# A recurrent time-mix layer and 16 routed experts on one core: the front, the receptance product and the hand-over to the experts in another order

## Chip, cores and metric

The kernel runs on one core of a Trainium2 chip. The metric is the time of one execution on the device in microseconds; the time given for a kernel is the median of its runs. Engine names are those of the profile: PE (matrix products), PEld (its weight loads), DVE, ACT, POOL, and SP, which here only issues DMAs.

## The reference, cut to what matters

```python
x = L0_attn_x                                  # 8 sequences of 512 tokens, 256 channels
xn = _layernorm(x)
# attention part, on xn
x = _ln(xn); xm = _mix(x)                      # each channel mixed with its neighbours in time
k = exp(minimum(xm @ Wk.T, 60)); v = xm @ Wv.T; r = xm @ Wr.T
y_t = (a + eu*k_t*v_t) / (b + eu*k_t); a = ed*a + k_t*v_t; b = ed*b + k_t     # over t
x = x + sigmoid(r) * y @ Wo.T
x = _ln(x); xm = _mix(x)
attn = x + sigmoid(xm @ Fr.T) * (square(relu(xm @ Fk.T)) @ Fv.T)
# expert part, on xn: each of 16 experts takes the 256 tokens with its largest logits
z = xn / rms(xn); logits = z @ router.T; probs = softmax(logits)
idx = top_k(logits.T, 256); gates = probs at idx
ffn = scatter_add(idx, gates * (gelu(z[idx] @ fc1.T) @ fc2.T)) / (sum of a token's gates)
out = L0_attn_x + attn + ffn
```

## The kernel before

The program is written by hand: each engine has its own list of instructions, and semaphores (`wait_ge`, `then_inc`) tie the lists together. An engine takes its list strictly in order, so the order of the code is the order of the work. Products are made in a split form: an operand is cut into a rounded high part and a low rest, and three products (high by high, high by low, low by high) are added.

**Front.** All 4096 tokens are normalised twice (the layer norm and the rms norm are folded into one scale and one offset per token, `stat` rows 8 and 9), in three batches: sequence 0, sequences 1 to 3, sequences 4 to 7. DVE takes the statistics (`bn`, L1041), POOL the two inverse square roots (`power1` L431, `power2` L436), DVE ends the scales (`scales`). DVE scales sequence 0 (L1111), ACT the other seven (`normalise`, L544). PE turns each sequence to channels (`stage_a`, L767), ACT copies it to `zT` (`channels`, L550), PE makes the router's logits (`logits`, L775), ACT adds the bias and sends them to memory (L559, L561). SP loads them back in another layout as `xsel` (L377) when all eight are stored. Beside that the attention part of sequence 0 is run to its second norm. `sign` (L1121 to L1128) on DVE needs `xsel` and a product on PE (`total`, L779), and starts a search by bits for each expert's threshold.

**Passes.** `one(b)`, b from 1 to 7, does the second half of sequence b-1 (`ffn`: Fr, Fk, Fv) together with the first half of sequence b from its value product on, and prepares sequence b+1. On PE the order in a pass is: `ffn(b-1)` with search totals between, `attention_out(b)` (Wo), the last two `hidden_out` (L811), then `key(b+1)`, `receptance(b+1)`, `x4_tokens(b-1)` (L884, L885), `z2_channels(b)` (L892), a search total, `value(b+1)`. `project` (L788, L789, then L793 for the low part of the input) makes the key, receptance, value and Fr products. In the same stretch DVE writes the output of sequence b-1 (`ffn_out`, L1241), mixes (`mix2`: L1266, L1150, L1152, L1153), ends a search step (`decide`: L1139, L1144) and runs the two scans of the keys (`scan_keys`, L1160); ACT makes z2 (`norm2`, L616), the mix inputs (L624, L625, L627), the tanh of the receptance (L599) and the high part of the mix (`xm2_high`, L584); POOL makes the low part (`low`, L445). `ffn(b)` starts with Fr, whose low part waits for POOL.

**Hand-over.** In pass 7 the thresholds are known. DVE writes one-hot lists of expert and place (L1335 to L1349), PE multiplies them (`tail_ids`, L921), DVE reduces the result to token numbers, which go to memory and come back as 32 rows (SP L397, L399), are transposed on PE (L848) and copied to `idx` (L1368). Then POOL gathers the rows of experts 0 and 1 (L497), PE turns them to channels (`rows_to_channels`, L984), and sequence 7's last sum (`x4_tokens`) stands between. The weights of expert 0 are loaded behind the token numbers (L401, L402).

**Experts.** 16 slots of two products (fc1, fc2) with gelu between, double buffered weights, gathers two experts ahead; POOL adds the gated rows to the output by scattered DMAs (L509), each expert's after all earlier ones have landed.

The order around the change is this, on PE after the search total of a pass, and on POOL at the very end:

```python
                if more:
                    key(b + 1)
                    receptance(b + 1)
                ...
                x4_tokens(b - 1, O_)
                z2_channels(b)
...
            scatter(E - 1, 1)
            pool.wait_ge(added, 2 * 16 * E)
```

Of the kernel before, what the change touches and what calls it, by code (L numbers as in the profile page):

```python
# [21 lines left out]
P = 128  # L22
NSEQ, T, C = 8, 512, 256
N = NSEQ * T
CC = C // P
# [24 lines left out]
NCONST = DIAG + 8  # L50


def build(nc, x, params, w_proj, w_fk, w_fv, router_w, router_b, fc1, fc1_b, fc2, fc2_b, const, bits_i, bits_f, out):
    rows = nc.dram_tensor("token_rows", (N, ROW), F32).ap()
    logit_rows = nc.dram_tensor("logit_rows", (NSEQ, E, T), F32).ap()
    index_rows = nc.dram_tensor("index_rows", (E, CAP), F32).ap()

    ctx = ExitStack()
    with ctx:
# [47 lines left out]

        wproj_h, wproj_l = (round_take(5 * CC * C).rearrange("p (w c o) -> p w c o", w=5, c=CC) for _ in range(2))
        wfk_h, wfk_l = (round_take(CC * H).rearrange("p (c o) -> p c o", c=CC) for _ in range(2))
        wfv = round_take(HF * C).bitcast(F32).rearrange("p (f o) -> p f o", f=HF)  # L110
        xm1_h, xm1_l, xm2_h, xm2_l, y_h, y_l = (round_take(CC * T).rearrange("p (c t) -> p c t", c=CC) for _ in range(6))

        taken[0] = 0
        w1_h, w1_l = ([round_take(CC * F).rearrange("p (c f) -> p c f", c=CC) for _ in range(2)] for _ in range(2))
        w2_h, w2_l = ([round_take(FF * C).rearrange("p (f d) -> p f d", f=FF) for _ in range(2)] for _ in range(2))
        xe_h, xe_l = ([round_take(CC * CAP).rearrange("p (c n) -> p c n", c=CC) for _ in range(2)] for _ in range(2))
# [53 lines left out]
        def zt_take(n):  # L170
# [4 lines left out]
        gt, eq, eqpre, mask, pre, pos = (zt_take(T) for _ in range(6))  # L175
        lt, ex, pt, mt = (zt_take(NT * E) for _ in range(4))
        pm = lt
        ph_i, pl_i = (zt_take(NT * E).bitcast(I32) for _ in range(2))
# [6 lines left out]
        idr = zt_take(P)[0:2 * E]  # L185
# [25 lines left out]
        params_in, weights_mixed = sem("params_in"), sem("weights_mixed")  # L211
# [34 lines left out]
        ids_ready, ids_stored, idr_in, idT_psum, idx_ready = (sem(n) for n in (  # L246
            "ids_ready", "ids_stored", "idr_in", "idT_psum", "idx_ready"))
# [98 lines left out]
        def _(sp):  # L346
# [8 lines left out]
            sp.dma_start(prm[:, :, :], params).then_inc(params_in, 16)  # L355
            load_x(0, 0)
# [5 lines left out]
            sp.dma_start(rw[:, :, :], router_w).then_inc(router_in, 16)  # L362
            sp.dma_start(rb[:, :], router_b).then_inc(router_in, 16)
            for b in range(NSEQ):
                sp.wait_ge(z_ready, b + 1)
                sp.dma_start(z_rows[b, :, :, 0:C], zst[b % 2]).then_inc(z_stored[b % 2], 16)
                if b == 0:
                    for i in range(4, NSEQ):
                        load_x(i, 3)
                    sp.dma_start(bit_i[:, :], bits_i).then_inc(router_in, 16)  # L370
# [25 lines left out]
            for g in range(2):  # L396
                sp.dma_start(ids_v[:, :, g, :], idf[:, g, :]).then_inc(ids_stored, 16)  # L397
# [26 lines left out]
        def _(pool):  # L424
# [13 lines left out]
            for g in range(2):  # L438
                power1(g)
                power2(g)  # L440
# [1041 lines left out]
```

## Time and profile before

| | |
|---|---|
| median of 3 runs (lowest, highest) | 669.47 us (669.04, 671.51) |
| the profiled execution | 670.96 us, span of its records 669.2 us |
| PE busy | 590.2 us, 88% of the span |
| DVE, ACT, POOL busy | 528.1, 352.1, 211.7 us |
| chain that ended last | PE 66%, DVE 16%, issue 6%, ACT 6% |

Four stages can be told apart in the profile's 40 slices: the front (to about 88 us), six equal passes (to about 370 us), the last pass with the hand-over (to about 466 us), and the experts with the last scatter. PE is busy in nine tenths or more of nearly every slice of the passes and of the experts, and in five to nine tenths of most slices of the front. A row of the timeline reads: start, duration, engine, line and operation, what is written and read, and in brackets how long the engine had been idle and what ended that.

### The profile page before, as it was taken

To read this page: it belongs to the slowest core of one execution; us is meant where nothing else is said; L and a number is where in the kernel's file an instruction comes from. 1 tells how busy PE (TensorE), PEld (TensorE's weight loads), DVE (VectorE), ACT (ScalarE), POOL (GpSimd) and SP (SyncE) were. 2 spreads that over 40 slices of the span, in tenths; PEclk is the share of its full clock that TensorE was granted. 3 is DMA by queue.
4 is the path that set the end of the run, shared out by engine and by line. 5 is a ranking of instruction groups with operands and counts; after the bars stand their busy time and mean duration, and the time that the engine had idled before them with its cause. 6 is when DMAs were issued, how large, how long until landed. Compare 5 with 4: busy or idle time off the path is not lost.

```text
span 669.2 us, 9942 instructions
## 1 busy us (share of the span) xinstructions
PE 590.2 (88%) x3311; PEld 463.4 (69%) x3311; DVE 528.1 (79%) x839; ACT 352.1 (53%) x572; POOL 211.7 (32%) x159
## 2 busy tenths in 40 slices
PE   0577889989999899899899996996999999999991
PEld 0342566756656666757667654665999999999991
DVE  4888289699698697796896998937788888888870
ACT  2388355355444453453553523426667777677750
POOL 1434221222113203203212212004266665666542
PEclk9989999999999999999999998999999999999997
DMA  6644300010000100100100101037486777878722
GB/s 218 223 152 132 95 31 0 1 64 1 32 31 0 63 0 0 63 0 0 63 0 0 63 1 63 1 110 270 175 266 190 257 226 203 280 198 252 225 24 31
DMA packets 36469, 66.99 MB, mean 100 GB/s; under 512 B 7744, under 2 KB 30560, under 8 KB 31840
## 3 DMA queue, kind: packets, MB, share of 16 engines
q1 hardware_dynamic: 29904, 56.76, 24.7%
q0 software_dynamic: 6144, 8.65, 7.2%
q10 hardware_dynamic: 400, 1.31, 0.7%
q8 instruction: 11, 0.18, 0.1%
q14 instruction: 10, 0.08, 0.0%
HBM read 52.54 MB, written 13.12 MB: 98 GB/s over the span
## 4 chain that ended last, share of the span: by engine, by line
PE 66%; DVE 16%; issue 6%; ACT 6%; DMA 2%; POOL 2%; SPq 1%; DVEq 0%; ACTq 0%; POOLq 0%
PE pair L811 12%; PE pair L260 12%; PE pair L262 11%; PE pair L261 11%; DVE arena L1160 4%; PE pair L793 2%; PE pair L788 2%; PE pair L789 2%; DVE arena L1176 1%; DMA zT<-in_x 1%; PE pair L775 1%; DVE arena L1170 1%; PE pair L876 1%; PE pair L870 1%; ACT arena L544 1%
## 5 line engine op out<-in xcount | busy, mean ns | idle before, releaser
L260 PE MATMUL pair<-rounded 128*128 128x256 f32 (+1 forms) x640 | 207.3, 324 | 0.0
L262 PE MATMUL pair<-rounded 128*128 128x256 f32 (+1 forms) x640 | 195.7, 306 | 0.0
L261 PE MATMUL pair<-rounded 128*128 128x256 f32 (+1 forms) x640 | 195.4, 305 | 0.0
L445 POOL TENSOR_TENSOR rounded<-arena,rounded 128x512 fp32r<-128x512 f32 (+1 forms) x44 | 71.9, 1647 | 274.2 <-DVE rounded L1205 157.4
L261 PEld LDWEIGHTS pair<-rounded 128*128 128x128 f32 x640 | 123.3, 193 | 8.1 <-issue 4.5
L260 PEld LDWEIGHTS pair<-rounded 128*128 128x128 f32 x640 | 123.3, 193 | 8.0 <-issue 4.5
L262 PEld LDWEIGHTS pair<-rounded 128*128 128x128 f32 x640 | 122.8, 192 | 5.5
L811 PE MATMUL pair<-h,rounded 128*128 128x512 f32 x256 | 119.0, 592 | 0.0
L608 ACT ACTIVATE h<-pair 128x512 f32<-128x512 f32 x64 | 38.2, 598 | 82.7 <-PE pair L262 81.9
L713 ACT ACTIVATE arena<-pair,arena 128x256 f32<-128x256 f32 x128 | 53.7, 471 | 49.4 <-PE pair L262 49.4
L811 PEld LDWEIGHTS pair<-h,rounded 128*128 128x128 f32 x256 | 47.7, 189 | 38.5 <-issue 34.6
L788 PE MATMUL pair<-rounded 128*128 128x512 f32 x128 | 57.9, 452 | 17.1 <-ACT rounded L584 13.7
L509 POOL DMA_INDIRECT y<-arena,idx_s x32 | 66.5, 2080 | 17.7 <-POOL idx_s L505 12.8
L789 PE MATMUL pair<-rounded 128*128 128x512 f32 x128 | 52.7, 412 | 0.0
L1195 DVE RECIPROCAL arena<-arena 128x1024 f32<-128x1024 f32 x8 | 52.4, 6548 | 0.1
L1160 DVE TENSOR_TENSOR_SCAN arena<-decay,arena 128x512 f32<-128x512 f32 x32 | 48.1, 1543 | 0.3
L788 PEld LDWEIGHTS pair<-rounded 128*128 128x128 f32 x128 | 25.2, 197 | 32.4 <-ACT rounded L584 17.8
L1384 DVE CAST rounded<-arena 128x512 fp32r<-128x512 f32 x64 | 28.5, 446 | 23.4 <-ACT arena L713 23.0
L1385 DVE TENSOR_TENSOR rounded<-arena,rounded 128x512 fp32r<-128x512 f32 x64 | 44.3, 693 | 2.2
L497 POOL DMA_INDIRECT arena<-token_rows,idx_g x32 | 39.4, 1232 | 17.8 <-POOL idx_g L493 12.9
L793 PE MATMUL pair<-rounded 128*128 128x512 f32 x128 | 36.8, 411 | 9.2 <-POOL rounded L445 9.2
L1389 DVE SCALAR_TENSOR_TENSOR rounded<-zT,prm,rounded 128x1024 fp32r<-128x1024 f32 x32 | 40.9, 1280 | 3.9 <-ACT rounded L694 3.4
(184 smaller groups left out, 958.1 us busy)
## 6 DMA issues: line engine op xcount, KB each, us to landing
zT<-in_fc SPq DMA_DIRECT2D x32, 1024.0 KB, 7.6
zT<-in_x SPq DMA_DIRECT2D x16, 256.0 KB, 4.4
token_rows<-arena SPq DMA_DIRECT2D x8, 512.0 KB, 3.0
arena<-in_x SPq DMA_DIRECT2D x8, 512.0 KB, 3.5
y<-arena SPq DMA_DIRECT2D x8, 512.0 KB, 2.9
arena<-in_fc_b SPq DMA_DIRECT2D x16, 128.0 KB, 4.1
arena<-in_w_proj SPq DMA_DIRECT2D x1, 1280.0 KB, 7.8
arena<-in_w_fk SPq DMA_DIRECT2D x1, 1024.0 KB, 6.6
```

Of the source, the lines that this page charges most:

```text
L260: nc.tensor.matmul(o, wh, xh, start=start, stop=False)
L261: nc.tensor.matmul(o, wh, xl, start=False, stop=False)
L262: return nc.tensor.matmul(o, wl, xh, start=False, stop=stop)
L445: G.tensor_tensor(lo, v, hi.bitcast(F32), ALU.subtract).then_inc(done, 1)
L509: G.indirect_dma_start(out=out, out_offset=bass.IndirectOffsetOnAxis(ap=idx_s[:, k, h:h + 1], axis=0), in_=yg[k][:, h, :], in_offset=None, ...
L713: last = A.activation(he[fp % 2][:, i, :], V_[:, fp % 2, i * CAP:(i + 1) * CAP], ACT.Gelu, bias=b1f[:, bass.ds(e * FF + 2 * fp + i, 1)])
L788: M.matmul(pair[:, m, :], wproj_h[:, w, c, o], x_h[:, c, :], start=(c == 0), stop=False)
L789: M.matmul(pair[:, m, :], wproj_l[:, w, c, o], x_h[:, c, :], start=False, stop=False)
L793: last = M.matmul(pair[:, m, :], wproj_h[:, w, c, m * P:(m + 1) * P], x_l[:, c, :], start=False, stop=(c == CC - 1))
L811: last = M.matmul(O_[:, m, :], wfv[:, f, m * P:(m + 1) * P], hr[f % 4][:, :], start=(f == 0), stop=(f == HF - 1))
L1160: ch.step(V.tensor_tensor_scan(state[:, c, 1:T + 1], decay[:, c:c + 1].to_broadcast([P, T]), v[:, c, :], 0.0, ALU.mult, ALU.add))
L1195: ch.step(V.reciprocal(den, den))
```

## The change

- **SP.** The router's weights and bias are loaded ahead of x instead of behind sequences 2 and 3. Expert 0's weights are loaded as soon as DVE has read the lists (`lists_read`), ahead of the gates; the token numbers no longer go through memory.
- **DVE, front.** The scales of sequence 0 no longer stand behind the statistics of sequence 2; those of sequences 2 and 3 and three weight splits come behind the first mix. The step that readies the third batch's second root stands ahead of the denominators. Sequence 6 is normalised by DVE. `mix2(0)` stands ahead of `clamp(1)` and `sign`.
- **POOL, front.** The roots of batches 1 and 2 stand behind the low part of the first mix.
- **PE and ACT, front.** `attention_out(0)` moves up, ahead of sequences 6 and 7; `z2_channels(0)` and `key(1)` then stand ahead of the last two logits, `value(1)` and `receptance(1)` behind them, and the search's first total last.
- **Passes.** `receptance(b+1)` moves behind `x4_tokens` and `z2_channels`; in the last pass `ffn_out` moves behind `mix2`.
- **Hand-over.** `tail_ids` is made group by group; a multiplication (`permuted`, `tail_permute`) replaces the way through memory. Expert 0's weight splits move up (ACT into sequence 7's `ffn`, DVE behind the indices), its rows are turned ahead of the last two `hidden_out`, and `x4_tokens(7)` goes into expert 0's slot. The split buffers are laid out anew, so that expert 0's do not cover what the last `ffn` reads.
- **End.** The last expert's final product is made half by half, and each half is added, gated and scattered by itself, with its index copy made ahead.

On PE in the steady part of a pass, from the end of the key product (L793 before, L820 now) to the value product; first before:

```order
L793 MATMUL pair<-rounded 128x512 x3
L788 MATMUL pair<-rounded 128x512 [waits xm1_ready,thf_ready]
...
L793 MATMUL pair<-rounded 128x512 [waits xm1_lo]
...
L884 MATMUL pair<-cst,arena 128x128 [waits x4_ready]
L885 MATMUL pair<-cst,arena 128x128
...
L892 MATMUL pair<-cst,arena 128x128 [waits z2_ready]
L892 MATMUL pair<-cst,arena 128x128 x7
L971 ISA [waits clamp_ready]
L779 MATMUL pair<-cnt,cst 128x1 [waits cnt_ready]
L788 MATMUL pair<-rounded 128x512 [waits xm1_ready,out_ready]
```

The same place in the change (L815, L816, L820 are `project`, L924 and L925 `x4_tokens`, L932 `z2_channels`, L806 `total`):

```order
L820 MATMUL pair<-rounded 128x512 x3
L924 MATMUL pair<-cst,arena 128x128 [waits x4_ready]
L925 MATMUL pair<-cst,arena 128x128
...
L932 MATMUL pair<-cst,arena 128x128 [waits z2_ready]
L932 MATMUL pair<-cst,arena 128x128 x7
L815 MATMUL pair<-rounded 128x512 [waits xm1_ready,thf_ready]
...
L820 MATMUL pair<-rounded 128x512 [waits xm1_lo]
...
L1019 ISA [waits clamp_ready]
L806 MATMUL pair<-cnt,cst 128x1 [waits cnt_ready]
L815 MATMUL pair<-rounded 128x512 [waits xm1_ready,out_ready]
```

The receptance product has gone from ahead of the two transposing steps to behind them.

On ACT at the end of the front, in the change (L556 `normalise`, L562 `channels`, L571 and L573 `logits`, L628 to L641 `norm2`, L606 `keys`, L611 the receptance's tanh):

```order
L556 ACTIVATE arena<-zT,stat 128x256 [waits z_stored1,zT_psum,scales_ready,z_ready]
...
L571 ACTIVATE h<-pair,rb 16x512 [waits lg_stored1,lg_psum]
...
L628 ACTIVATE arena<-pair,sm 128x256 [waits ln2_ready]
...
L638 ACTIVATE arena<-pair,prm 128x512 [waits xm1_ready,z_stored0,z2T_done]
...
L606 ACTIVATE arena<-arena 128x1024 [waits clamp_ready]
L571 ACTIVATE h<-pair,rb 16x512 [waits lg_stored0,lg_psum]
L573 DMA logit_rows<-h 16x512 [waits lg_ready]
L571 ACTIVATE h<-pair,rb 16x512 [waits lg_stored1,lg_psum]
L573 DMA logit_rows<-h 16x512 [waits lg_ready]
L611 ACTIVATE arena<-pair 128x1024 [waits y_ready,r_done]
```

Before, all eight logits stood ahead of `norm2`; now the last two stand behind it and behind the keys of sequence 1.

```diff
             sp.dma_start(prm[:, :, :], params).then_inc(params_in, 16)
+            sp.dma_start(rw[:, :, :], router_w).then_inc(router_in, 16)
+            sp.dma_start(rb[:, :], router_b).then_inc(router_in, 16)
             load_x(0, 0)
...
+            sp.wait_ge(lists_read, 1)
+            sp.dma_start(w1[0], fc1[0]).then_inc(w1_in[0], 16)
+            sp.dma_start(w2[0], fc2[0]).then_inc(w2_in[0], 16)
             sp.wait_ge(gates_ready, 1)
...
-            sp.wait_ge(ids_stored, 32)
-            sp.dma_start(idr, index_rows.rearrange("e (h n) -> (e h) n", n=P)).then_inc(idr_in, 16)
...
             xm1_low(0)
-            power1(2)
-            power2(2)
+            for g in range(1, 3):
+                power1(g)
+                power2(g)
...
-            scatter(E - 1, 1)
+            pool.wait_ge(added, 2 * 16 * (E - 2))
+            G.tensor_copy(idx_s[:, 1, :], idx[:, 2 * E - 2:2 * E]).then_inc(idx_s_ready, 1)
+            pool.wait_ge(idx_s_ready, E + 1)
+            pool.wait_ge(added, 2 * 16 * (E - 1))
+            for h in range(HALVES):
+                pool.wait_ge(yg_ready, E + h)
...
+            def first_weights(f):
+                if f == 4:
+                    for i in range(2):
+                        w1_high(0, 0, i)
+                    for i in range(2):
+                        w2_high(0, 0, i)
...
+            def tail_permute(g):
+                pe.wait_ge(perm_ready, g + 1)
+                M.matmul(V_[:, g, 256:272], perm[:, g, :, :].rearrange("p h l -> p (h l)"), cst[:, HALF:HALF + 16],
+                         start=True, stop=True).then_inc(idT_psum, 1)
...
-            for b in range(2, NSEQ):
+            for b in range(2, 6):
                 stage_a(b)
                 logits(b - 2)
             pe.wait_ge(proj_low, 5)
+            attention_out(0, 0)
+            for b in range(6, NSEQ):
+                stage_a(b)
+                logits(b - 2)
+            z2_channels(0)
+            pe.wait_ge(zT_ready, NSEQ)
+            key(1)
             logits(NSEQ - 2)
-            attention_out(0, 0)
             logits(NSEQ - 1)
-            key(1)
+            value(1)
             pe.wait_ge(lg_ready, NSEQ)
-            pe.wait_ge(th_ready, 1)
             receptance(1)
+            pe.wait_ge(clamp_ready, 2)
             pe.wait_ge(cnt_ready, 1)
-            total(O_[:, 0, 0:1]).then_inc(total_done, 1)
-            z2_channels(0)
-            pe.wait_ge(total_read, 1)
-            value(1)
+            total(K_[:, 1, 0:1]).then_inc(total_done, 1)
...
                 if more:
                     key(b + 1)
-                    receptance(b + 1)
                 else:
                     tail_tokens()
                 x4_tokens(b - 1, O_)
                 z2_channels(b)
                 if more:
+                    receptance(b + 1)
                     pe.wait_ge(clamp_ready, b + 2)
...
             def slot(e, k):
                 fc1_pair(e, k, 0)
-                if not first_of(e):
+                if first_of(e):
+                    x4_tokens(NSEQ - 1, R_)
+                else:
                     fc2_pair(e - 1, 1 - k, 2)
...
-            dve.wait_ge(x_in[2], 64)
-            bn(2)
+            router_weights()
             scales(0)
...
             mix1(1, 1)
+            normalise(6)
...
-                ffn_out(b - 1, O_)
+                if more:
+                    ffn_out(b - 1, O_)
                 mix2(b)
+                if not more:
+                    ffn_out(b - 1, O_)
...
+                V.tensor_tensor(perm[:, g, :, :], idf[:, g, :].unsqueeze(1).to_broadcast([P, 8, 16]),
+                                cst[:, EIGHTH:EIGHTH + 8].unsqueeze(2).to_broadcast([P, 8, 16]), ALU.mult).then_inc(perm_ready, 1)
```

## Rows read from the trace of the kernel before

**Rows 1.** Groups by line, passes 1 to 6 (88 to 370 us): busy, idle before.

```profile
L788 PE MATMUL pair<-rounded 128*128 128x512 f32 x96 | 41.9, 437 | 4.9 <-DVE arena L1241 2.5 <-ACT rounded L584 1.5
...
L793 PE MATMUL pair<-rounded 128*128 128x512 f32 x98 | 27.2, 398 | 6.1 <-POOL rounded L445 6.1
...
L779 PE MATMUL pair<-cnt,cst 128*128 128x1 f32 x60 | 9.0, 219 | 4.1 <-DVE junk L1131 4.1
```

**Rows 2.** Timeline of PE in one pass: start, us, engine, operation, idle before.

```profile
267.52 0.39 PE L788 MATMUL pair<-rounded 128*128 128x512 f32 x1
...
270.24 0.27 PE L884 MATMUL pair<-cst,arena 128*128 128x128 f32 x1
...
271.99 1.04 PE L892 MATMUL pair<-cst,arena 128*128 128x128 f32 x8
```

**Rows 3.** Timeline of ACT, POOL and DVE in the same pass.

```profile
264.95 1.22 DVE L1236 SCALAR_TENSOR_TENSOR arena<-arena,pair 128x1024 f32<-128x1024 f32 x1 [0.99 <-PE pair L811]
...
266.28 1.94 ACT L616 ACTIVATE arena<-pair,sm 128x256 f32<-128x256 f32 x4 [5.28 <-DVE sm L1255]
...
273.14 0.78 ACT L624 ACTIVATE arena<-pair,prm 128x512 f32<-128x512 f32 x1 [3.11 <-PE pair L892]
...
275.15 1.03 ACT L599 ACTIVATE arena<-pair 128x1024 f32<-128x1024 f32 x1
...
276.77 3.42 POOL L445 TENSOR_TENSOR rounded<-arena,rounded 128x512 fp32r<-128x512 f32 x2 [11.72 <-ACT rounded L584]
...
277.53 3.73 DVE L1160 TENSOR_TENSOR_SCAN arena<-decay,arena 128x512 f32<-128x512 f32 x2
```

**Rows 4.** Timeline of the front, all engines.

```profile
14.37 1.41 DVE L1041 BATCH_NORM_STATS2 gates<-zT 128x6 f32<-128x256 f32 x4 [5.29 <-DMA zT<-in_x]
...
16.21 1.38 DVE L1111 TENSOR_SCALAR arena<-zT,stat 128x256 f32<-128x256 f32 x4
...
64.18 1.22 DVE L1305 TENSOR_SCALAR arena<-arena 128x2048 f32<-128x2048 f32 x1
...
74.27 1.89 PE L775 MATMUL pair<-zT,rwn 128*16 128x512 f32 x4
...
78.54 0.33 SPq L377 DMA_DIRECT2D xsel<-logit_rows  x1
...
83.16 0.69 DVE L1121 TENSOR_SCALAR_CACHE_REDUCE junk<-xsel 128x512 bf16<-128x512 f32 x1
...
85.69 0.81 DVE L1266 TENSOR_SCALAR arena<-pair,gain,bias 128x512 f32<-128x512 f32 x1
...
89.30 4.45 DVE L1160 TENSOR_TENSOR_SCAN arena<-decay,arena 128x512 f32<-128x512 f32 x2
...
95.57 2.33 DVE L1160 TENSOR_TENSOR_SCAN arena<-decay,arena 128x512 f32<-128x512 f32 x2
```

**Rows 5.** DMA issues: what, queue, count, size, median us to landing.

```profile
token_rows<-arena SPq DMA_DIRECT2D x8, 512.0 KB, 3.0
```

**Rows 6.** Timeline of the hand-over, PE and DVE.

```profile
410.46 1.23 DVE L1241 TENSOR_TENSOR arena<-pair,arena 128x1024 f32<-128x1024 f32 x1
...
433.94 7.16 PE L921 MATMUL pair<-arena 128*128 128x256 bf16 x64 [0.59 <-DVE arena L1349]
...
450.51 3.70 PE L811 MATMUL pair<-h,rounded 128*128 128x512 f32 x8
...
450.69 0.19 DVE L1368 CAST idx<-pair 128x32 uint32<-128x32 f32 x1 [7.46 <-PE pair L848]
...
456.66 0.66 PE L984 MATMUL pair<-cst,arena 128*128 128x128 f32 x4 [2.45 <-DMA arena<-token_rows,idx_g]
...
465.50 0.97 PE L984 MATMUL pair<-cst,arena 128*128 128x128 f32 x4 [3.57 <-DMA arena<-token_rows,idx_g]
```

**Rows 7.** Busy time by stretch behind the second gather: PE, PEld, DVE, ACT, POOL, PEclk, DMA.

```profile
466.10:469.20 3.10, 3.10 (x17) 3.10 (x15) 0.98 (x1) 0.73 (x2) 0.00 (x0) 0.52 1.08 414
```

**Rows 8.** Timeline of POOL at the end.

```profile
657.88 1.55 POOL L509 DMA_INDIRECT y<-arena,idx_s  x1 [0.76 <-POOL idx_s L505]
```

More of the change, by code:

```diff
@@ L655, in _ @@
                 logits(b - 2)
+            xm1_high(1)
+            act.wait_ge(z_ready, 7)
+            normalise(7)
+            channels(6)
+            logits(4)
+            channels(7)
+            logits(5)
+            act.wait_ge(fv_halved, 1)
+            A.dma_start(wfv, raw_fv).then_inc(fv_placed, 16)
+            norm2(0, None)
+            xm2_high(0)
+            keys(1)
             logits(NSEQ - 2)
             logits(NSEQ - 1)
-            xm1_high(1)
-            act.wait_ge(fv_halved, 1)
-            A.dma_start(wfv, raw_fv).then_inc(fv_placed, 16)
-            norm2(0, 1)
             receptance(1)
-            xm2_high(0)
             for k in range(2):
@@ L741, in slot @@
                     w2_high(e + 1, 1 - k, 1)
[L743 to L745 removed]
+            def first_weights(f):
[4 more added lines that the diff above has]
+                        w2_high(0, 0, i)
+            ffn(NSEQ - 1, first_weights)
             rows_high(0, 0)
[L747 to L748 removed]
             A.activation(warm[:, :], prm[:, NORM_W, 0:1], ACT.Gelu)
@@ L935, in _ @@
             pe.wait_ge(rwn_ready, 1)
-            for b in range(2, NSEQ):
+            for b in range(2, 6):
                 stage_a(b)
@@ L1024, in slot @@
                 fc2_pair(e, k, 1)
-            rows_to_channels(0, 0)
-            x4_tokens(NSEQ - 1, R_)
             experts(pe, slot)
             fc2_pair(E - 1, 1, 2)
-            fc2_pair(E - 1, 1, 3)
+            pe.wait_ge(hel_ready, 4 * E)
+            for h in range(HALVES):
+                for i in range(2):
+                    last = fc2_product(1, 3, i, h)
+                last.then_inc(fc2_done, 1)
         @block.vector
@@ L1088, in scales, with normalise @@
                 tell(dve, V.scalar_tensor_tensor(stat[:, 9, s], stat[:, 0, s], -1.0, stat[:, 8, s], ALU.mult, ALU.mult), scales_ready, g + 1)
+            def normalise(b):
+                if b >= 2:
+                    dve.wait_ge(z_ready, b)
+                    dve.wait_ge(z_stored[b % 2], 16 * (b // 2))
+                    dve.wait_ge(zT_psum, b - 1)
+                for j in range(TT):
+                    t = b * TT + j
+                    ins = V.tensor_scalar(zst[b % 2][:, j, :], xz[:, j // 2, b, j % 2, :], stat[:, 8, t:t + 1],
+                                          stat[:, 9, t:t + 1], ALU.mult, ALU.add)
+                ins.then_inc(z_ready, 1)
             def proj_lows(lo, hi):
@@ L1419, in slot @@
                 split_hidden(e, 3)
+            permuted(0)
+            permuted(1)
+            indices(0)
             for c in range(CC):
                 w1_low(0, 0, c)
+            indices(1)
+            for half in range(2):
+                w2_low(0, 0, half)
             split_rows(0, 0)
-            w2_low(0, 0, 0)
+            ffn_end(NSEQ - 1)
             ffn_out(NSEQ - 1, R_)
             experts(dve, slot)
-            result(E - 1, 1)
+            for h in range(HALVES):
+                last_result(h)
 def kernel(**inputs):
```

172 lines of the change are left out of this document (96 added, 76 removed).

## The prediction

> **What bounds the kernel now.** I read the profile in this order. First its 40 slices: they give the four stages and show PE nearly full in the passes and the experts. There only a wait of PE itself can be won, so the next view is the groups by line of the six passes, with what ended PE's idle time [rows 1]. Three groups carry almost all of it: 4.9 us ahead of the first products of `project` (2.5 of them for `ffn_out`), 6.1 us ahead of the products with the low part (POOL's `low`), 4.1 us ahead of the search totals. That is 15.1 us, 2.5 in each pass. Then I followed one pass on the timeline, PE first [rows 2], then the three engines that PE waits for [rows 3]. Then the front, where PE waits often and the question is which chain ends last [rows 4, 5], the hand-over, where PE stands still twice [rows 6, 7], and POOL at the end [rows 8].
>
> The sum is made against the profiled execution, 670.96 us, which lies 1.5 above the median of the runs, 669.47.
>
> **The passes: receptance behind the transposing steps.** In the pass shown, receptance starts at 267.52 and `x4_tokens` at 270.24, so receptance is 2.72 long; `z2_channels` starts at 271.99, so `x4_tokens` is 1.75 long [rows 2]. In the change `x4_tokens` starts at 267.52 and `z2_channels` at 267.52 + 1.75 = 269.27. Are their inputs there? The sum that `x4_tokens` reads is done at 264.95 + 1.22 = 266.17, and ACT's `norm2` at 266.28 + 1.94 = 268.22 [rows 3]. So neither waits, and 1.05 us is left for the later one. All that hangs on `z2_channels` comes up to 2.72 earlier.
>
> What is late next? ACT's three passes over its result began at 273.14 and now begin at 270.42; the scans on DVE began 277.53 - 273.14 = 4.39 behind that, so now at 274.81. But ACT's tanh, which stood at 275.15 only because ACT was busy, now waits for receptance, which begins behind the eight products of `z2_channels` (at the pace of the sixteen of `x4_tokens`, 1.75 / 16 each, 0.87) and ends near 269.27 + 0.87 + 2.72 = 272.86; I add 0.3 until ACT may start, an estimate: 273.15, or 2.0 earlier. POOL's `low` began 276.77 - 275.15 = 1.62 behind the tanh, so now at 274.77 [rows 3]. The two arrive within 0.04 us of each other. This matters because they disturb one another: two scans took 2.33 us with no POOL beside them and 4.45 and 3.73 with it [rows 3, 4].
>
> If `low` starts first, it ends 3.4 later as before, so 2.0 earlier than before; the 0.42 for `ffn_out` (2.5 / 6), the 1.02 for `low` (6.1 / 6) and the 0.68 for the totals (4.1 / 6) all go [rows 1]: 2.1 a pass. If the scans start first, `low` is held back and I take back 0.8 of that, a little over half of the 1.4 by which the scans are longer beside `low` (3.73 - 2.33): 1.3 a pass. Both orders will occur; I take 1.7. In six passes that is **10.2** (7.8 to 12.6). Nothing is added in a pass: no instruction and no DMA is new, and the total stays behind `z2_channels`.
>
> The Trainium skill, page "SBUF — State Buffer", section "SBUF: two separate sides", states that the port pair shared by VectorE and GpSimd is an exclusive lock: whichever starts first has it for its whole instruction. The longer scans beside `low` agree with this; by that rule the passes would all give the one or all the other end, and its two times stand among the rivals.
>
> **The front.** DVE loses its wait of 5.29 us for sequence 2 [rows 4], but this is a gain for the first mix alone: the statistics of sequences 1 to 3 still come through DVE, now behind that mix. So the front's middle starts between 0 and 5.29 earlier; I take 1.3, near the lower end, since the next statistics fill the place. Now sequence 6 is normalised by DVE, behind the second mix. DVE came out of that mix at 64.18; 64.18 - 1.3 + 1.38 (one sequence's normalise on DVE) = 64.3 [rows 4]. Behind it sequence 7's on ACT, its turn on PE and the copy: I take 5.4 for the three (an estimate: ACT's four normalising steps at 0.5 each, its copy, a turn on PE), so that the last `channels` ends at about 69.7. Then one logits product (1.89), and `norm2` (1.94 in the pass), `z2_channels` (1.04) and `key(1)` (2.72, here taken as 3.2 with its waits), then the last two logits (2 x 1.89) [rows 2 to 4]: `xsel` is sent for at about 83.4, where it was 78.54. It lands 3.0 (the median of 512 KB from memory) to 4.6 us later (83.16 - 78.54) [rows 4, 5]: 86.4 to 88.0. `sign` needs 85.69 - 83.16 = 2.5, so the first pass's scans start between 88.9 and 90.5, where they started at 89.30; but `mix2` of sequence 0 no longer stands behind `sign`, POOL's `low` is over by then, and the scans take 2.33 and not 4.45 [rows 4]. They end at 91.2 to 92.8, before at 93.75. I take **1.5** (from 5 lost, if `xsel` is a whole 4.9 later and nothing is won, to 3 gained). The wait for `xsel` no longer holds up the mix, only the search.
>
> **The hand-over.** PE stands still 2.45 us ahead of the first turning of gathered rows and 3.57 ahead of the second [rows 6]. In the 3.10 us behind the second, PE ran at a granted clock of 0.52, the lower of the two levels (1.2 GHz), and did 3.10 x 0.48 = 1.5 us less work than at full clock [rows 7]; with no stop ahead of it this goes too. Together 7.5. Why the stops go: DVE stood still 7.46 us before it could make `idx` at 450.69 [rows 6], most of it for the way through memory; the two small products and multiplications instead are near 0.2 each, so `idx` comes some 7 us earlier (about 443.5), and both gathers with it. The first turning moves ahead of two `hidden_out`, 3.70 us of products that began at 450.51; its rows, wanted by PE at 450.5, would be there at 456.66 - 7.2 = 449.5, 1.0 us in hand. The second was reached at 465.50 - 3.57 = 461.93, now 2.45 sooner, 459.5; its rows come at 465.50 - 7.2 = 458.3, 1.2 in hand [rows 6]. Costs: `ffn_out` (1.23) moves behind `mix2`, directly ahead of the lists, where PE already waits 0.59 [rows 6]. DVE has the same to do in any case: 0 to 1.23, taken as 0.7; the permuting products 0.2. So 7.5 - 0.9 = **6.6**. Lower bound: the second stop stays with its lower clock, 2.45 - 0.9 = 1.5; upper 7.5. Expert 0's weights, loaded earlier, lie beside the last `ffn`, which reads nothing of memory, and cost nothing; if they take bandwidth from the gathers, the 1.0 and 1.2 in hand go first.
>
> **The end.** The copy and the 0.76 us behind it leave POOL's path, and one half is issued earlier, so up to 0.76 + 1.55 [rows 8]; but each scatter waits for the landing of those ahead. Between 0 and 2.3 I take **0.7**, about the wait for the copy.
>
> **Sum.** 1.5 + 10.2 + 6.6 + 0.7 = 19.0. Profiled execution 670.96 - 19.0 = 652.0; median 669.47 - 19.0 = **650.5**.
>
> **Rivals.**
> - **All passes fall on one side of the tie.** For it: the two starts differ by 0.04 us, and every pass repeats the same instructions. Against: the traced starts of one pass vary about as much. `low` first: 10.2 becomes 12.6, so 648.1; scans first: 7.8, so 652.9. Chance 0.2 together.
> - **The front loses.** `xsel` at 83.4 lands late, the search's first total holds PE ahead of the first pass, and -5 takes the place of +1.5: 657.0. For it: the two logits now stand behind the key [rows 4]. Against: the scans no longer share DVE with `low`. Chance 0.12.
> - **The passes give nothing.** Receptance's tanh stands ahead of the mix's high part on ACT. If the end of receptance, and with it the tanh, comes no earlier than before (275.15 rather than my 273.15), `low` is late as before, and only the front, the hand-over and the end are won: 669.47 - 8.8 = 660.7. Against: receptance's end moves by 1.75 + 0.87 and stays under 275.15 by 2. Chance 0.08.
> - **Slower.** Receptance was the cover under which `norm2` ended. If `norm2` (268.22 [rows 3]) comes so much later that `z2_channels` stops PE, each pass pays that stop: with 8.8 won elsewhere, a median over 672.8 needs -12.1 from the passes, 2.0 in each, and so `norm2` about 1.05 + 2.0 = 3.1 later than now. Nothing ahead of it on ACT moves. This case gives 673 and more. Chance 0.03.
>
> **How the numbers follow.** The forecast itself has a chance of 0.57. A measurement of this kernel can tell about 0.5%, 3.3 us, from no change. Forecast, tie, front and passes all lie more than 3.3 below 669.47: faster 0.94 (forecast 0.57, tie 0.2, front 0.12 and, of 0.08, 0.05, as some of that case lies with a hand-over at its lower bound, 665.8, and a lost front); same 0.03; slower 0.03. The range: upward, the front's rival at 657.0 and some 3 of the hand-over's lower bound, 660; downward, the passes at 12.6 (-2.4), the front at 3 (-1.5), the hand-over and the end at their upper bounds (-2.5 together, half of it likely): about 643. Left out are the last two rivals and corners of the first, less than 0.2.
>
> **What would show it.** In the changed kernel's groups of the passes, the wait for `low` should fall from 6.1 to 2 or less, that for `ffn_out` from 2.5 to 0; `z2_channels` should show no wait of its own for `norm2`. Scans and `low` should start within 0.2 us of each other. `xsel` should be issued near 83.4 and the first scans end before 93.7. At the hand-over the two turnings should show no wait and the stretch behind them full clock. It is wrong if PE waits for `norm2` in the passes, if the front's end moves later than now, or if `low`'s wait stays.

## The result, and the profile after

The changed kernel takes 654.71 us (median of 4 runs, 654.22 to 655.81); the kernel before, timed beside it, 669.90. The ratio is 0.9773, 95% interval 0.9749 to 0.9796: faster by 15.2 us, where 19.0 were forecast. The profiled execution of the change took 654.22 us, span 652.4.

To see where the time went, I cut both traces at the same product on PE: the first of Fk, directly behind Fr's low part, in every pass. Before, these start at 93.76, 140.67, ... 375.03 and 421.02; in the change at 95.65, 140.80, ... 365.05 and 410.87. With the last product (654.92 and 638.45) and the last issue of a scatter (659.74 and 642.81) this gives

| stretch | before | change | difference | forecast |
|---|---|---|---|---|
| start to the first Fk | 93.76 | 95.65 | +1.9 | -1.5 |
| six passes | 281.27 | 269.40 | -11.9 | -10.2 |
| last pass | 45.99 | 45.82 | -0.2 | |
| hand-over and experts | 233.90 | 227.58 | -6.3 | -6.6 |
| last product to the last scatter's issue | 4.82 | 4.36 | -0.5 | -0.7 |

The sum is -17.0, and the spans differ by 16.8. So three terms came out close to their size, and the front lost where a gain was forecast. The first Fk of one pass, before and in the change:

```profile
281.27 0.39 PE L260 MATMUL pair<-rounded 128*128 128x512 f32 x1
...
275.36 0.40 PE L268 MATMUL pair<-rounded 128*128 128x512 f32 x1
```

**The passes.** These are the groups by line of PE, 84 to 366 us, with busy time, mean duration, idle time ahead and what ended it; they answer to [rows 1].

```profile
L815 PE MATMUL pair<-rounded 128*128 128x512 f32 x108 | 46.0, 426 | 0.3 <-ACT arena L611 0.3
...
L820 PE MATMUL pair<-rounded 128*128 128x512 f32 x108 | 30.0, 399 | 2.1 <-POOL rounded L447 2.1
...
L806 PE MATMUL pair<-cnt,cst 128*128 128x1 f32 x62 | 9.3, 220 | 4.7 <-DVE junk L1184 4.2 <-DVE junk L1174 0.5
```

The wait for `ffn_out` is gone, that for the low part fell from 6.1 to 2.1, and the totals' wait stayed (4.1 before, 4.2 now; the 0.5 and the 0.3 are the front's last waits, at 92 to 93 us). The next rows are one pass on the timeline: PE, then POOL, then DVE; they answer to [rows 2, 3].

```profile
265.37 1.04 PE L932 MATMUL pair<-cst,arena 128*128 128x128 f32 x8
...
274.31 1.21 PE L820 MATMUL pair<-rounded 128*128 128x512 f32 x4 [0.34 <-POOL rounded L447]
...
270.82 3.44 POOL L447 TENSOR_TENSOR rounded<-arena,rounded 128x512 fp32r<-128x512 f32 x2 [9.67 <-ACT rounded L596]
...
270.92 4.42 DVE L1213 TENSOR_TENSOR_SCAN arena<-decay,arena 128x512 f32<-128x512 f32 x2
```

`z2_channels` shows no wait: `norm2` is ready in time. POOL's low part starts 0.10 us ahead of DVE's scans here, and 0.01 to 0.10 ahead in all six passes; the scans take 4.4 to 4.5 us.

**The front.** First PE, then ACT, SP and DVE on the timeline, 75 to 94 us; they answer to [rows 4].

```profile
75.85 1.97 PE L932 MATMUL pair<-cst,arena 128*128 128x128 f32 x8 [3.65 <-ACT arena L628]
...
82.31 1.89 PE L802 MATMUL pair<-zT,rwn 128*16 128x512 f32 x4
...
82.80 0.63 ACT L596 ACTIVATE rounded<-arena 128x512 fp32r<-128x512 f32 x1 [1.94 <-DVE arena L1206]
83.93 1.06 ACT L606 ACTIVATE arena<-arena 128x1024 f32<-128x1024 f32 x1 [0.51 <-DVE arena L1210]
84.89 0.66 ACT L571 ACTIVATE h<-pair,rb 16x512 f32<-16x512 f32 x1
...
86.00 0.68 ACT L571 ACTIVATE h<-pair,rb 16x512 f32<-16x512 f32 x1 [0.44 <-PE pair L802]
...
88.34 0.33 SPq L385 DMA_DIRECT2D xsel<-logit_rows  x1
...
91.29 0.69 DVE L1174 TENSOR_SCALAR_CACHE_REDUCE junk<-xsel 128x512 bf16<-128x512 f32 x1 [7.40 <-DMA xsel<-logit_rows]
...
93.55 2.34 DVE L1213 TENSOR_TENSOR_SCAN arena<-decay,arena 128x512 f32<-128x512 f32 x2
```

PE stood 3.65 us ahead of `z2_channels`, and on ACT the last two of the eight logits (84.89, 86.00) stand behind the second high part (82.80) and the keys of sequence 1 (83.93). `xsel` was sent for at 88.34, before at 78.54; DVE stood 7.40 us for it. The scans are undisturbed now, 2.34 us, but begin at 93.55 instead of 89.30. The granted clock in this stretch, windows with busy time of PE, PEld, DVE, ACT, POOL, then PEclk:

```profile
75.80:82.30 6.50, 6.45 (x20) 5.17 (x20) 3.63 (x4) 2.74 (x4) 1.28 (x1) 0.56 0.19 77
82.30:92.00 9.70, 9.29 (x33) 5.12 (x32) 2.29 (x4) 3.31 (x5) 1.26 (x1) 1.00 0.29 87
```

**Hand-over and end.** PE waits nowhere for gathered rows. The windows that answer to [rows 7], and POOL's last two scatters, to [rows 8]:

```profile
436.00:442.00 6.00, 6.00 (x23) 3.61 (x22) 2.35 (x4) 2.46 (x4) 3.72 (x6) 1.00 0.18 48
442.00:448.00 6.00, 6.00 (x32) 3.99 (x31) 1.99 (x3) 2.87 (x6) 2.85 (x4) 1.00 0.98 367
```

```profile
640.95 1.55 POOL L534 DMA_INDIRECT y<-arena,idx_s  x1 [2.84 <-DMA y<-arena,idx_s]
642.81 1.55 POOL L534 DMA_INDIRECT y<-arena,idx_s  x1 [0.30 <-issue]
```

PE is busy without a break at full clock. The last scatters wait 2.84 us, no longer for ACT or the copy but for the landing of the ones ahead.

### The profile page after: what moved, and what is told of

Its sections match the earlier page's. It is cut to its first block, busy times and chain, and to the rows that moved or that the text cites. A ratio compares the mean times of both kernels' runs of the same rounds, so it can differ in the third digit from the quotient of the medians.

```text
span 652.4 us, 9966 instructions
## 1 busy us (share of the span) xinstructions
PE 586.8 (90%) x3314; PEld 465.2 (71%) x3314; DVE 533.8 (82%) x848; ACT 349.8 (54%) x568; POOL 211.5 (32%) x159
## 4 chain that ended last, share of the span: by engine, by line
PE 61%; DVE 20%; issue 8%; ACT 4%; POOL 2%; DMA 2%; SPq 0%; DVEq 0%; ACTq 0%; POOLq 0%
PE pair L838 13%; PE pair L268 12%; PE pair L270 11%; PE pair L269 11%; DVE arena L1213 5%; DVE arena L1231 1%; DVE arena L1205 1%; PE pair L932 1%; DVE gates L1088 1%; DVE arena L1223 1%; PE pair L961 1%; PE pair L848 1%; PE pair L924 1%; PE pair L910 1%; PE pair L916 1%
## 5 line engine op out<-in xcount | busy, mean ns | idle before, releaser
L514 POOL DMA_INDIRECT y<-arena,idx_s x30 | 63.4, 2115 | 16.6 <-POOL idx_s L510 12.1
L815 PE MATMUL pair<-rounded 128*128 128x512 f32 x128 | 57.1, 446 | 11.3 <-ACT rounded L596 11.0
L816 PE MATMUL pair<-rounded 128*128 128x512 f32 x128 | 52.7, 412 | 0.0
L1213 DVE TENSOR_TENSOR_SCAN arena<-decay,arena 128x512 f32<-128x512 f32 x32 | 50.2, 1608 | 2.0 <-ACT arena L606 1.7
L502 POOL DMA_INDIRECT arena<-token_rows,idx_g x32 | 36.9, 1155 | 17.8 <-POOL idx_g L498 12.0
L622 ACT ACTIVATE h<-h 128x512 f32<-128x512 f32 x64 | 40.4, 631 | 2.0
L815 PEld LDWEIGHTS pair<-rounded 128*128 128x128 f32 x128 | 25.7, 201 | 20.1 <-issue 7.8
```

Of the source, the lines that this page charges most:

```text
L514: G.indirect_dma_start(out=out, out_offset=bass.IndirectOffsetOnAxis(ap=idx_s[:, k, h:h + 1], axis=0), in_=yg[k][:, h, :], in_offset=None, ...
L815: M.matmul(pair[:, m, :], wproj_h[:, w, c, o], x_h[:, c, :], start=(c == 0), stop=False)
L816: M.matmul(pair[:, m, :], wproj_l[:, w, c, o], x_h[:, c, :], start=False, stop=False)
L1213: ch.step(V.tensor_tensor_scan(state[:, c, 1:T + 1], decay[:, c:c + 1].to_broadcast([P, T]), v[:, c, :], 0.0, ALU.mult, ALU.add))
```

## Experiments

Each kernel was timed beside the kernel before, whose median was 669.8 to 670.9 in these sessions. It was 670.9, 1.0 above that beside the change, for the gathers delayed, the end as before, the two edits and the three, so their distances from the change are uncertain by about as much.

### The passes: the receptance product alone, and put back

```diff
                     key(b + 1)
-                    receptance(b + 1)
...
                 z2_channels(b)
                 if more:
+                    receptance(b + 1)
```

This edit alone in the kernel before, with nothing else of the change:

> The kernel before with nothing but the receptance product moved behind z2_channels. Theory C (this move alone makes the gain of the passes): passes of 44.85 us instead of 46.87, 12 us under the kernel before, 658. Rival D (the passes also need the new front or the new places in memory): a gain of 8 us or less, 662 or more.

657.81 us, ratio 0.9813 (0.9779 to 0.9848): 12.0 us under the kernel before. From the second Fk on the passes take 44.83 us.

The same edit taken out of the change:

> The change with the receptance product back ahead of x4_tokens. Theory C: passes of 46.87 us again, 12 us over the change, 666.7. Rival D: 662.5 or less.

667.65 us, ratio 0.9964 (0.9947 to 0.9982): 12.9 over the change. The passes take 46.85 to 46.89 us again, and the six together 280.31, 10.9 more than in the change; in the traces another 2.3 stands in the front, where the first Fk came at 97.95, and 1.0 behind the last pass. Seven kernels here have this front unchanged, and in their profiled executions that product starts between 95.36 and 97.95, so 2.6 us of a single execution mean little. Both times theory C: this one move is the whole gain of the passes, and all the rest of the change together is worth some 2 to 5 us.

### The front: the last two logits ahead of the key product

```diff
-            z2_channels(0)
-            pe.wait_ge(zT_ready, NSEQ)
-            key(1)
             logits(NSEQ - 2)
             logits(NSEQ - 1)
+            z2_channels(0)
+            key(1)
             value(1)
```

On ACT the two logits go between the two parts of `norm2(0)`, ahead of the high part and the keys.

> Theory A (the front's loss comes from the last two logits standing behind the key product of sequence 1): xsel is sent for near 79.5 us instead of 88.3, the stop of 3.65 us ahead of z2_channels is filled, the first scans end near 89 to 90 instead of 95.8, and the time is 6 us under the change, 648.7 (646 to 651). Rival B (the loss is in DVE's mix and the clamp, not in the search): the first scans move by under 1 us, the time stays at 654.7 within 1.

647.71 us, ratio 0.9663 (0.9634 to 0.9693): 7.0 under the change. Theory A. The logits' products fill PE's stop; PE, SP and DVE in this kernel:

```profile
75.81 1.09 PE L933 MATMUL pair<-cst,arena 128*128 128x128 f32 x8 [0.22 <-ACT arena L628]
...
79.08 0.33 SPq L385 DMA_DIRECT2D xsel<-logit_rows  x1
...
86.28 2.34 DVE L1213 TENSOR_TENSOR_SCAN arena<-decay,arena 128x512 f32<-128x512 f32 x2
```

`z2_channels` starts where it did (75.81, 75.85), since `norm2` sets that; `xsel` is sent for 9.3 us sooner and the first scans start 7.3 sooner. What counts is the end of these scans: the first Fk of the next pass follows it by 44.90 us here (88.62 to 133.52), by 44.91 in the change (95.89 to 140.80) and by 44.90 in the kernel with four products below (97.77 to 142.67).

### The front: what of the loss is the clock?

The last edit gave back two things at once: the logits' place and the clock. So products that nobody reads (a logits-shaped product into an idle bank) were put into PE's stop, and the order left alone:

```diff
+            for i in range(7):
+                M.matmul(O_[0:E, i % 2, :], rwn[:, 0, :], zT_c[:, 0, 0:T], start=True, stop=True)
             z2_channels(0)
```

> The change with seven products whose result nobody reads in PE's stop ahead of z2_channels in the front. Theory E (PE's lower clock behind that stop costs 2 us of the front): z2_channels and the key product take 0.9 and 2.8 us instead of 1.6 and 4.8, xsel is sent for 2 us sooner, the time is 2 us under the change, 652.7. Rival F (the clock falls for another reason, or what it gives back is waited for elsewhere): 654.7 within 0.7.

656.70 us, ratio 0.9807 (0.9777 to 0.9837), no gain. Seven were too many: they took 6.17 us, and `z2_channels` came 2.2 later. With four:

> As e4_filler with four products, 3.5 us, which fit into the stop of 3.65. Theory E2 (what sends xsel late is ACT's list, where the last two logits stand behind the keys of sequence 1, and not the clock of the key product): z2_channels and the key product run at full clock and end 2.5 us sooner, the keys and xsel come only 0.9 sooner, 653.8. Rival E (the clock is what costs): xsel 2 us or more sooner, 652.5 or less.

656.31 us, ratio 0.9789 (0.9762 to 0.9815), and the time settles nothing: in the profiled execution the clock had fallen already behind PE's stop of 2.99 us ahead of sequence 6, where it had stayed up in the change. What does settle it is the distance from `z2_channels` to `xsel`, which holds for both. The seven products' kernel, then the four's:

```profile
78.06 1.10 PE L932 MATMUL pair<-cst,arena 128*128 128x128 f32 x8
...
89.67 0.33 SPq L385 DMA_DIRECT2D xsel<-logit_rows  x1
```

```profile
66.30:72.00 5.70, 5.61 (x13) 2.18 (x14) 3.62 (x16) 3.12 (x6) 1.01 (x1) 0.50 0.52 184
78.60:82.40 3.80, 3.78 (x21) 3.01 (x21) 1.86 (x3) 2.39 (x4) 0.00 (x0) 1.00 0.32 129
```

```profile
78.62 1.09 PE L932 MATMUL pair<-cst,arena 128*128 128x128 f32 x8 [0.22 <-ACT arena L628]
...
90.24 0.33 SPq L385 DMA_DIRECT2D xsel<-logit_rows  x1
```

At full clock `xsel` follows 11.61 and 11.62 us behind the start of `z2_channels`; in the change, at a mean clock of 0.56, 12.49. So the lower clock cost 0.9 us of the search's start: what `z2_channels` itself loses (1.97 against 1.10). That the key product took 4.84 (77.47 to 82.31) instead of 2.9 is hidden, because the logits behind it wait on ACT anyway. Theory E2 on the mechanism; its time, 653.8, was not reached.

### The passes: who goes first, the scans or the low part?

```diff
                 if more:
-                    decide(b, 4)
                     scan_keys(b + 1)
+                    decide(b, 4)
```

> The change with the last step of the search behind the scans of the keys in a pass, so that these start 0.6 us sooner than now, ahead of POOL's low part. Theory G (both slow each other whoever starts first): low and scans take 3.4 and 4.4 us as now, the scans end 0.6 sooner, the totals wait 0.1 instead of 0.7 in a pass: 3 us under the change, 651.7. Rival H (who starts first keeps the other out for a whole instruction): the first scan takes 1.2 us, low starts or lasts up to 1.2 longer, PE waits 1.5 instead of 0.34 for it in a pass: 661.

651.55 us, ratio 0.9719 (0.9694 to 0.9744): 3.2 under the change; a pass takes 44.27. The time is theory G's, but not the reason. PE's waits in the whole run (for what, total, times, longest):

```profile
PE pair L820 <- POOL rounded L447: 4.2, 6, 0.7
...
PE pair L806 <- DVE junk L1184: 0.7, 1, 0.7
```

The totals' wait goes (4.2 to 0.7) and the low part's doubles (2.1 to 4.2). One pass, DVE and POOL; the second row of each engine shows the second of its two instructions alone:

```profile
224.15 3.38 DVE L1213 TENSOR_TENSOR_SCAN arena<-decay,arena 128x512 f32<-128x512 f32 x2
...
225.28 2.25 DVE L1213 TENSOR_TENSOR_SCAN arena<-decay,arena 128x512 f32<-128x512 f32 x1
...
224.85 3.75 POOL L447 TENSOR_TENSOR rounded<-arena,rounded 128x512 fp32r<-128x512 f32 x2 [9.70 <-ACT rounded L596]
...
226.41 2.20 POOL L447 TENSOR_TENSOR rounded<-arena,rounded 128x512 fp32r<-128x512 f32 x1
```

The first scan takes 1.13 us, about as alone (2.33 for two, [rows 4]). The first low part starts inside it and lasts until 226.41, which is 1.13 behind the scan's end at 225.28. The second scan starts at 225.28 and ends at 227.53, 1.12 behind 226.41; the second low part ends at 228.61, 1.08 behind that. From the first low part on, each instruction stands until the other engine's has ended, and then takes its own 1.1 us. In the change it is the same with POOL first: low ends first, the scans end a whole turn later, 4.4 us. So rival H had the mechanism and the wrong price: an engine is kept out for one instruction of the other at a time. The scans lose 1.0 us when they go second (4.42 against 3.38); the two low parts, which start 0.6 to 0.7 us into the first scan, lose 0.3 to 0.4 (3.75 and 3.84 against 3.44), and PE's wait for them grows from 0.34 to 0.7, not to 1.5. Since the totals' wait of 0.65 hangs on the scans' end, these should go first.

### The passes: the low part ahead of the mix's end

```diff
+                xm2_high(b, (0,))
                 if more:
                     receptance(b + 1)
-                xm2_high(b)
+                xm2_high(b, (1,))
```

> The change with the first half of the mix's high part ahead of the receptance's tanh on ACT, so that POOL's first low part starts 1.3 us sooner, beside DVE's mix and not beside its scans. Theory I: PE's wait for low (2.1 in six passes) goes and nothing comes for it, 652.6. Rival J: the mix on DVE beside POOL takes 1.9 instead of 0.75 us, as in the front, the scans start 1.1 later and the totals wait that much longer in each pass: 4 us over the change, 658.7.

655.75 us, ratio 0.9788 (0.9756 to 0.9819), not told apart from the change (its first Fk came 1.4 later), and from the second on the passes take 44.87 to 44.93, where the change has 44.82 to 44.89. Neither theory: PE's wait for low stays (2.4). The low part now holds up the mix (1.88 instead of 0.75 us), but the scans, with only one low part beside them, take 3.38 instead of 4.42, so they end as late as before. The hold-up has moved from one instruction of DVE to another.

```profile
271.21 1.88 DVE L1209 SCALAR_TENSOR_TENSOR arena<-arena,prm 128x512 f32<-128x512 f32 x1
...
273.73 3.38 DVE L1216 TENSOR_TENSOR_SCAN arena<-decay,arena 128x512 f32<-128x512 f32 x2
```

### The hand-over

Expert 0's rows turned behind the last hidden products, with `x4_tokens(7)` at once:

```diff
-                    rows_to_channels(0, 0)
                     hidden_out(b, HF - 2)
                     hidden_out(b, HF - 1)
+                    rows_to_channels(0, 0)
+                    x4_tokens(NSEQ - 1, R_)
```

The call of `x4_tokens` in expert 0's slot goes.

> The change with expert 0's rows turned behind the last two hidden products, and x4_tokens(7) at once behind them, as before; the token numbers still don't go through memory. Theory K (the gain of the hand-over comes from the numbers' shorter way; the order on PE only hides the splits): no wait for gathered rows, but PE stops some 3 us for the rows' split and for x4: 657.7. Rival L (the order is nothing): 654.7 within 0.7. Rival M (the order is most of it): the two stops return, 660 or more.

658.40 us, ratio 0.9829 (0.9794 to 0.9864): 3.7 over the change. Theory K: no wait for gathered rows, but one for x4.

```profile
448.16 0.37 PE L925 MATMUL pair<-cst,arena 128*128 128x128 f32 x1 [2.61 <-DVE arena L1288]
```

The stop is the split of the rows on ACT and DVE with x4's sum behind it. Behind the stop the granted clock was the lower one (a mean of 0.57 from 448 to 452 us): the sixteen products of `x4_tokens` start 0.21 us apart, in the change 0.11, which costs another 1.7. Stop and clock are 4.3, and the stretch behind the last pass is 4.2 longer. How much of the stop is due to the turning and how much to the place of `x4_tokens`, this run does not tell, as it moved both.

The gathers delayed, by two powers on POOL ahead of them whose result is not read:

```diff
+            pool.wait_ge(idx_ready, 2)
+            for o in (4, 6):
+                G.tensor_tensor(stat[:, o, TT * 4:TT * 8], stat[:, o - 1, TT * 4:TT * 8], negh[:, TT * 4:TT * 8], ALU.pow)
             gather(0, 0)
```

> The change with two powers on POOL, some 6 us, ahead of the first gathers; their result is not read. Theory N (the rows of expert 0 come just in time, so the 7 us saved on the way through memory are what the hand-over gained): PE stops some 5.5 us at the first turning, 660. Rival O (the rows had 3 us or more in hand): 657.5 or less.

664.05 us, ratio 0.9902 (0.9869 to 0.9935): 9.3 over the change, more than theory N. POOL issued 443.67 instead of 436.95, 6.7 later. PE on the timeline and the windows:

```profile
448.07 1.12 PE L851 MATMUL pair<-cst,arena 128*128 128x128 f32 x4 [6.47 <-DMA arena<-token_rows,idx_g]
...
448.98 5.86 PE L841 MATMUL pair<-h,rounded 128*128 128x512 f32 x8
```

```profile
442.00:448.00 6.00, 0.00 (x0) 0.00 (x0) 0.00 (x0) 0.00 (x0) 4.03 (x6) 0.89 0.18 48
448.00:454.00 6.00, 5.93 (x11) 3.11 (x12) 0.77 (x2) 2.08 (x3) 3.15 (x5) 0.54 0.89 317
```

PE stood 6.47 of the 6.7 us, so the rows had some 0.25 us in hand in the change; and behind the stop the clock was 0.54, so that the hidden products took 5.86 us where they took 3.70 before [rows 6]. Stop and clock together, 6.5 + 2.2 + some 0.5 of the first turning (1.12 against 0.60), are 9.2, about what the time shows.

### The end as before

```diff
-            for h in range(HALVES):
-                last_result(h)
+            result(E - 1, 1)
```

PE, ACT and POOL are put back likewise.

> The change with the end as before: the last product in one, one addition, the index copy behind the gates. Theory P (the end gave little, since the last rows wait for expert 14's to land): 0.4 to 0.7 over the change, 655.2; from the last product to the last issue of a scatter 4.8 us as before instead of 4.4. Rival Q (the halves and the copy gave their whole price): 1.5 to 2.5 over, 656.7.

655.75 us, ratio 0.9774 (0.9746 to 0.9803). From the last product to the last scatter's issue 4.82 us, against 4.36: 0.5, within theory P's bounds. The medians differ by 1.0, but the ratios of the two kernels (0.9773 and 0.9774) cannot be told apart.

### Together

The logits' place and the scans ahead of `decide`:

> The edits of e1_logits_first and e5_scans_first together. If the search's start in the front and the totals in the passes are separate losses, the gains add: 7.0 and 3.2 under the change, 644.5 (643 to 646). If the last pass is bounded by DVE's list (PE's wait for the lists was 1.0 us in the change, 2.5 with e1), part of them stays there: 646 to 648.

644.09 us, ratio 0.9597 (0.9570 to 0.9624): the gains add, 10.6 under the change. The third edit puts sequence 6 back on ACT:

```diff
+            normalise(6)
             xm1_high(1)
-            act.wait_ge(z_ready, 7)
             normalise(7)
```

and takes it out of DVE's list.

> As e9_both, with sequence 6 normalised by ACT ahead of the high part of the mix, as before, instead of by DVE. Theory R (DVE, which reaches it only behind its mix, holds up the last two sequences): PE's stop of 3.1 us ahead of sequence 6 goes, the first scans come 2 to 3 us sooner than in e9_both, and so does the end. Rival S (the two engines' work in this stretch is what bounds it, or the last pass gives it back): within 1 us of e9_both.

640.58 us, ratio 0.9546 (0.9519 to 0.9572), 3.5 under the two edits. Theory R: PE's stop ahead of sequence 6 is gone, and `xsel` and the first scans come 2.0 sooner than with the logits' edit alone. (In the traced execution of the two edits they come later still, the scans at 89.17, but there the clock had fallen to 0.50 from 66 to 72 us, so that trace is no measure of this edit.)

```profile
77.07 0.33 SPq L385 DMA_DIRECT2D xsel<-logit_rows  x1
...
84.29 2.34 DVE L1213 TENSOR_TENSOR_SCAN arena<-decay,arena 128x512 f32<-128x512 f32 x2
```

This is the fastest version tried: 14.1 us under the change.

## Why the prediction held, and where it did not

Of the signs that the prediction named for its being wrong, one came: the front's end moved later (the first scans end at 95.89, before at 93.75). PE doesn't wait for `norm2` in the passes, and the wait for low fell to 2.1, just over the 2 that was named.

**Passes, 10.2 forecast, 11.9 measured.** The replay of one pass was right: `x4_tokens` and `z2_channels` moved up without a wait, the scans by all of it, the tanh and low by 2.0, and the two came to within 0.1 us of each other. The term was mis-sized at "Both orders will occur; I take 1.7": low started first in every pass, which is the first rival's condition, and that case, 2.1, came out at 2.0. That it came so close is partly luck, as the parts of the 2.1 were wrong. The totals' 0.68 did not go, as the scans end a full turn behind low and so keep their distance to PE. In its place went short stops between Fr's high products, for the high part of the mix, which the idle column does not show in full: from the start of value's low part to that of Fr's it is 275.52 to 280.24, 4.72, before, and 271.08 to 274.31, 3.23, in the change. That is 1.5, of which low's wait is 0.65. With 0.42 for `ffn_out` this makes 1.9. The two rows of before (that at 274.31 stands above):

```profile
275.52 0.85 PE L793 MATMUL pair<-rounded 128*128 128x512 f32 x3
...
280.24 1.20 PE L793 MATMUL pair<-rounded 128*128 128x512 f32 x4 [0.99 <-POOL rounded L445]
```

**Front, 1.5 gained forecast, 1.9 lost.** The step that failed is "then the last two logits (2 x 1.89) [rows 2 to 4]: `xsel` is sent for at about 83.4". It went by PE's order alone. On ACT these two logits stand behind the high part of the mix and behind the keys, which hang on DVE's clamp behind its mix: ACT took them at 84.89 and 86.00, and `xsel` went out at 88.34. A second part lay on DVE, which finished normalising sequence 6 at 66.16, where the working had 64.3: it came out of its mix 0.3 us sooner than before, not 1.3, and took 2.32 us, not 1.38, beside a low part on POOL.

```profile
63.84 2.32 DVE L1144 TENSOR_SCALAR arena<-zT,stat 128x256 f32<-128x256 f32 x4
```

So `z2_channels` started at 75.85, where the terms of the working give 73.5; the third edit, which gives that sequence back to ACT, bears this out with 3.5 us. The lower clock behind PE's stop cost 0.9. The working's own sum is off as well: its terms from 69.7 on (1.89, 1.94, 1.04, 3.2 and 2 x 1.89) lead to 81.5 and not to 83.4, so `xsel` was missed by 6.8 and not by 4.9. What followed `xsel` came as forecast, 2.95 us until DVE had it and undisturbed scans of 2.34, the 2.95 with some luck: the 3.0 was the time of a store of 512 KB [rows 5], and `xsel` is a load of half that size. The rival with the front lost was the right one in its sign and its reason (`xsel` late), at 3.4 from the forecast term instead of 6.5. The edit of the logits' place confirms it: `xsel` at 79.08, and 7.0 us.

**Hand-over, 6.6 forecast, 6.3 measured.** Both stops and the lower clock went. But the "1.0 us in hand" was some 0.25, as the delayed gathers showed, and in three other kernels (logits first, scans first, receptance put back) PE waits 0.8 us there. One reason stands on POOL. The first gather went out 3.50 us behind the first `idx` (433.45 to 436.95), before 1.55 behind it (450.69 [rows 6] to 452.24): its two copies of the indices took 0.95 and 1.26 us beside the first weight splits, which the change has put on DVE there. Before, they took 0.19 each.

```profile
433.90 0.95 POOL L524 COPY idx_s<-idx 128x2 uint32<-128x2 uint32 x1 [26.17 <-DMA token_rows<-gates]
434.79 1.26 POOL L498 COPY idx_g<-idx 128x2 uint32<-128x2 uint32 x1
...
433.53 2.47 DVE L1453 SCALAR_TENSOR_TENSOR rounded<-zT,prm,rounded 128x1024 fp32r<-128x1024 f32 x2
```

In the kernel with the delayed gathers the second copy comes when DVE has ended its splits, and takes 0.18 again:

```profile
442.58 0.18 POOL L498 COPY idx_g<-idx 128x2 uint32<-128x2 uint32 x1
```

And the order on PE isn't what hides the gathers: it hides the splits of the rows and x4's sum, 3.7 us with the lower clock that a stop there brings.

**End, 0.7 forecast, 0.5 measured**, with the bound that was named: the landing of the scatters ahead. The times alone do not show this term, as the kernel with the old end has the same ratio.

**The sum.** Of the 3.8 us between 19.0 and 15.2, the front is 3.4 and the hand-over with the end 0.5; the passes, the last one with them, give 1.9 back. The other 1.8 lie between profiled execution and median: that of before stood 1.1 over its median of 669.90, that of the change 0.5 under its own, and the stretches add up to 17.0 where the spans differ by 16.8. The lower end of the range, "about 643", does not come out of its own terms either: 650.5 - 2.4 - 1.5 - 2.5 = 644.1.

The Trainium skill, page "SBUF — State Buffer", section "SBUF: two separate sides", calls the port pair that VectorE and GpSimd share an exclusive lock, held for a whole instruction by whoever starts first; it counts to this a VectorE instruction with two SBUF inputs beside a GpSimd instruction that reads SBUF, as the scan and the subtraction here. The rows of the scans-first kernel agree instruction by instruction (1.13 alone, 2.25 and 2.20 with one instruction of the other ahead).

## What to carry to other kernels

A product that is moved must be followed on the engine that reads its result: the logits were early enough on PE and late on ACT, and putting them back gave 7.0 us, more than the front had lost. When one engine is full in every pass, look for the chain that a long product stands in front of; moving 2.7 us of work behind two short steps gave 2.0 us a pass with nothing added. Where DVE and POOL read the same memory at the same time, decide by the order of the code which of them goes first, by whose end is awaited.

## What the runs showed of the hardware

- A scan and POOL's subtraction that start within 0.1 us of each other don't slow each other evenly: they alternate, one instruction each, so that two scans of 1.1 us take 4.4 when POOL starts first. They take 3.4 when DVE starts first, 0.6 to 0.7 us ahead.
- The clock. After a stop of about 3 us on PE the granted clock fell in some executions and not in others, with the same work up to there: ahead of sequence 6 it stayed at 1.00 behind a stop of 3.14 us in the change, and was 0.61 (66 to 70 us) behind the same 3.14 in the change with receptance put back, and 0.50 behind 2.99 in the kernel with four products. Elsewhere the stretch behind a stop had a mean of 0.57 behind 2.61 us, 0.56 behind 3.65 and 0.54 behind 6.47. What decides it was not settled. The window behind the 3.14 us, in the change:

```profile
66.20:72.20 6.00, 5.80 (x24) 2.32 (x24) 3.54 (x15) 4.66 (x7) 1.01 (x1) 1.00 0.52 180
```
